# Recommender tower on one core: a tile's packing issued by SP and ScalarE, with the two sample halves kept apart

**Profile.** The page is one execution under the profiler, slowest core; times in us unless marked ns, Lnnn a source line. Parts: engine busy times, 40 slices in busy tenths (PEclk is TensorE's granted clock), DMA queues, the critical chain, the costliest instruction groups (busy, mean ns, idle before and its releaser), DMA issues.

```text
span 490.4 us, 16651 instructions
## 1 busy us (share of the span) xinstructions
PE 355.2 (72%) x7480; PEld 254.9 (52%) x7480; DVE 265.0 (54%) x504; ACT 156.0 (32%) x221; POOL 338.2 (69%) x320
## 2 busy tenths in 40 slices
PE   0675245885986698999876798999959475765882
PEld 0664235775664475766744667577535242423341
DVE  3687699965552978583636966666240415041110
ACT  1428321322154334241453224233631322214020
POOL 5787878777777787787777878777777777740000
PEclk9879575566999879899997798999979595978797
DMA  6985231342333234323233322222312222221200
GB/s 193 411 316 173 85 127 23 73 102 67 56 78 65 77 86 101 90 71 62 64 55 100 87 42 56 39 37 38 62 32 41 36 38 35 39 46 23 52 1 0
DMA packets 63480, 38.95 MB, mean 79 GB/s; under 512 B 51505, under 2 KB 58417, under 8 KB 63281
## 3 DMA queue, kind: packets, MB, share of 16 engines
q1 hardware_dynamic: 51732, 34.80, 24.2%
q0 software_dynamic: 9984, 2.58, 6.0%
q10 hardware_dynamic: 1692, 0.51, 0.4%
HBM read 26.79 MB, written 0.13 MB: 55 GB/s over the span
## 4 chain that ended last, share of the span: by engine, by line
PE 35%; SPq 18%; DVE 13%; ACT 10%; DMA 8%; issue 8%; POOL 6%; another core or an unknown queue 0%; DVEq 0%; ACTq 0%; POOLq 0%
SPq L344 17%; PE hid_ps L686 16%; PE look_ps L658 7%; PE gram_ps L677 7%; POOL emb L412 6%; DVE onehot L446 5%; DMA ids_bc<-ids_dram 4%; PE mid_ps L714 4%; ACT z_both L817 3%; ACT gram L768 3%; DVE z_both L507 2%; DVE turned L550 2%; ACT looked L787 1%; DMA z_both<-dense 1%; DVE w_sb L614 1%
## 5 line engine op out<-in xcount | busy, mean ns | idle before, releaser
L412 POOL DMA_INDIRECT emb<-tbl,gidx x312 | 337.5, 1082 | 97.4 <-issue 93.0
L686 PE MATMUL hid_ps<-w_sb,z_both 127*128 127x512 f16 x528 | 134.5, 406 | 17.9 <-DVE z_both L507 17.1
L658 PE MATMUL look_ps<-parts,onehot 125*128 125x64 f16 x1836 | 82.5, 212 | 67.3 <-DVE onehot L446 56.8
L658 PEld LDWEIGHTS look_ps<-parts,onehot 125*128 125x128 f16 x1836 | 76.8, 111 | 79.0 <-issue 35.4
L446 DVE TENSOR_SCALAR onehot<-ids_bc,rows 125x2048 f16<-125x2048 f16 (+1 forms) x144 | 92.9, 696 | 21.5 <-PE look_ps L658 15.1
L686 PEld LDWEIGHTS hid_ps<-w_sb,z_both 127*128 127x128 f16 x528 | 50.9, 103 | 78.2 <-DVE z_both L507 17.9
L677 PE MATMUL gram_ps<-turned 32*64 32x50 f16 x4096 | 56.8, 201 | 28.9 <-ACT gram L768 24.1
L507 DVE SCALAR_TENSOR_TENSOR z_both<-z_both 127x1408 f16<-127x1408 f32 x16 | 26.0, 1625 | 94.6 <-ACT z_both L817 94.6
L768 ACT ACTIVATE gram<-gram_ps 114x784 f32<-114x784 f32 x64 | 52.5, 820 | 60.2 <-PE gram_ps L677 56.8
L677 PEld LDWEIGHTS gram_ps<-turned 32*64 32x64 f16 x4096 | 45.4, 110 | 41.9 <-ACT gram L768 27.5
L787 ACT ACTIVATE looked<-look_ps 128x1024 f16<-128x1024 f32 (+1 forms) x28 | 26.7, 954 | 111.5 <-PE look_ps L658 111.5
(11 more groups left out here) (42 smaller groups left out, 118.8 us busy)
## 6 DMA issues: line engine op xcount, KB each, us to landing
ids_bc<-ids_dram SPq DMA_DIRECT2D x28, 512.0 KB
emb<-tbl,gidx POOLq DMA_INDIRECT x312
z_both<-gram SPq DMA_DIRECT2D x31, 121.0 KB
z_both<-w SPq DMA_DIRECT2D x1, 2816.0 KB
z_both<-gram SPq DMA_DIRECT2D x31, 90.8 KB
z_both<-gram SPq DMA_DIRECT2D x155, 6.2 KB
z_both<-gram SPq DMA_DIRECT2D x31, 60.5 KB
gram<-small SPq DMA_DIRECT2D x2, 512.0 KB, 4.9
```

Of the source, the lines that this page charges most:

```text
L412: pool.indirect_dma_start(emb[:, T % TPC, f, :], None, big[f], bass.IndirectOffsetOnAxis(ap=gidx[:, T, f:f + 1], axis=0)).then_inc(gathere ...
L658: last = nc.tensor.matmul(bank[:, half, at:at + width], onehot[0:TP, at_ring, i, t * TILE:(t + 1) * TILE], moving.rearrange("p i s d -> p ...
L686: return nc.tensor.matmul(hid_ps[:, :], z_parts[0:KP, T % 2, x, k, :], w1_sb[0:KP, k, w, :], start=(i == 0), stop=(i == L1_MM - 1))
```

**Old kernel.**

| what | value |
|---|---|
| time, median of 3 runs | 492.59 us (492.17 to 493.05) |
| the profiled execution: its time, its span | 492.17 us, 490.4 us |
| busy: PE, DVE, ACT, POOL | 355.2, 265.0, 156.0, 338.2 us |
| chain that ended last: PE, issue on SP's queue, DVE, ACT | 35%, 18%, 13%, 10% |
| 312 gathers: busy, idle before them | 337.5 us (mean 1082 ns), 97.4 us, of it 93.0 with nothing waited for |
| DMA queue q1 (SP): packets, share of 16 engines | 51,732, 24.2% |
| packets under 512 B, of 63,480 | 51,505 |

**Task.**

```python
e = stack([tbl_f[ids[:, f]] for f in range(50)], axis=1)      # [2048, 50, 16]
gram = einsum('bid,bjd->bij', e, e)
z = gram[:, I, J]                                             # i < j: 1225 products
h = concatenate([z, dense_ctx], axis=1)                       # 1241
h = maximum(h @ W_top1 + b_top1, 0)                           # 512
h = maximum(h @ W_top2 + b_top2, 0)                           # 256
y = h @ W_top3                                                # 1
```

**Patch.** SP issues the nine pieces of the first sample half of every tile and the dense features; ScalarE issues the nine of the second half at the end of its slot (in the drain loop, behind the split of the tile before). `z` gets a dimension for the half ahead of the column, so that a piece is one run of up to 11 x 64 numbers per partition on both sides, and the dense features are laid out on the host to match. ScalarE's split reads `z` in the old order through strides; VectorE's split becomes two instructions, one for each half.

```diff
-        z = z_both[:, 0, :].rearrange("p (i k b) -> p i k b", i=2, b=TILE)
+        z = z_both[:, 0, :].rearrange("p (i a k b) -> p i a k b", i=2, a=TWO, b=COLS)
...
             r0, nr, c0, ncol, p0, k0 = piece
-            return (z[p0:p0 + nr, T % 2, k0:k0 + ncol, a * COLS:(a + 1) * COLS],
-                    gram[a * STEP + r0:a * STEP + r0 + nr, T % 2, c0 * COLS:(c0 + ncol) * COLS]
-                    .rearrange("p (j b) -> p j b", b=COLS))
+            return (z[p0:p0 + nr, T % 2, a, k0:k0 + ncol, :].rearrange("p k b -> p (k b)"),
+                    gram[a * STEP + r0:a * STEP + r0 + nr, T % 2, c0 * COLS:(c0 + ncol) * COLS])
+        def products(T):
+            return z[0:KP, T % 2, :, :, :].rearrange("p a k b -> p k a b")
+        def halves(T, x):
+            return z_parts[0:KP, T % 2, x, :, :].rearrange("p k (a b) -> p k a b", a=TWO)
...
-            def pack(T, sides=range(TWO)):                       # SP
+            def pack(T):
...
-                for a in sides:
-                    for piece in PIECES:
-                        out, src = piece_of(piece, T, a)
-                        sp.dma_start(out, src).then_inc(packed[T % 2], 16)
-                sp.dma_start(z[DENSE_P:KP, T % 2, 0:DENSE_K, :],
-                             dense[:, :, T * TILE:(T + 1) * TILE]).then_inc(dense_in[T % 2], 16)
+                for piece in PIECES:
+                    out, src = piece_of(piece, T, 0)
+                    sp.dma_start(out, src).then_inc(packed[T % 2], 16)
+                sp.dma_start(z[DENSE_P:KP, T % 2, :, 0:DENSE_K, :].rearrange("p a k b -> p a (k b)"),
+                             dense[:, T, :, :]).then_inc(dense_in[T % 2], 16)
...
                 dve.wait_ge(z_hi, T + 1)
-                nc.vector.scalar_tensor_tensor(z_parts[0:KP, T % 2, 1, :, :], z[0:KP, T % 2, :, :], ZSCALE,
-                                               z_parts[0:KP, T % 2, 0, :, :], ALU.mult, ALU.subtract)\
-                    .then_inc(z_split, 1)
+                for a in range(TWO):
+                    last = nc.vector.scalar_tensor_tensor(halves(T, 1)[:, :, a, :], products(T)[:, :, a, :], ZSCALE,
+                                                          halves(T, 0)[:, :, a, :], ALU.mult, ALU.subtract)
+                last.then_inc(z_split, 1)
...
+            def pack(T):                                         # ScalarE
+                if T >= 2:
+                    act.wait_ge(z_split, T - 1)
+                if T == 0:
+                    act.wait_ge(w1_ready, 1)
+                act.wait_ge(gram_copied, EVACS * (T + 1))
+                for piece in PIECES:
+                    out, src = piece_of(piece, T, 1)
+                    act.dma_start(out, src).then_inc(packed[T % 2], 16)
...
-                nc.scalar.activation(z_parts[0:KP, T % 2, 0, :, :], z[0:KP, T % 2, :, :], ACT.Copy, scale=ZSCALE)\
-                    .then_inc(z_hi, 1)
+                nc.scalar.activation(halves(T, 0), products(T), ACT.Copy, scale=ZSCALE).then_inc(z_hi, 1)
...
                     if g == 4 and T >= 2:                        # ScalarE, slot(T)
                         split_products(T - 2)
+                if T >= 1:
+                    pack(T - 1)
...
                 split_products(T - 1)                            # ScalarE, drain loop
-                if T == NTILES - 1:
-                    ...
+                pack(T)
                 for g in range(L2_STEP):
                     copy_mlp(T - 1, g)
```

More of the change, by code:

```diff
@@ L384, in _ @@
                     pack(T - 1)
-            pack(NTILES - 1, (0,))
+            pack(NTILES - 1)
             for first, end in ((0, NTILES - 1), (NTILES - 1, NTILES)):
@@ L616, in _ @@
                     dve.wait_ge(w1_lo, 1)
-                    nc.vector.memset(z[96:128, :, TOP:ONE_K, :], 0.0)
-                    nc.vector.memset(z[96:128, :, ONE_K, :], 1.0).then_inc(w1_ready, 1)
+                    for a in range(TWO):
+                        nc.vector.memset(z[96:128, :, a, TOP:ONE_K, :], 0.0)
+                        last = nc.vector.memset(z[96:128, :, a, ONE_K, :], 1.0)
+                    last.then_inc(w1_ready, 1)
             first = (NCH - 1) * TPC
@@ L941 @@
     w1 = np.concatenate([a["W_top1"], np.zeros((1, HID1), np.float32), a["b_top1"].reshape(1, HID1)])[at]
-    dense = a["dense_ctx"].reshape(NTILES, Q, EVACS, SLOTS, TWO, ND).transpose(5, 0, 4, 2, 1, 3)\
-        .reshape(DENSE_R, DENSE_K, B)
+    dense = a["dense_ctx"].reshape(NTILES, Q, EVACS, SLOTS, TWO, DENSE_R, DENSE_K).transpose(5, 0, 4, 6, 2, 1, 3)\
+        .reshape(DENSE_R, NTILES, TWO, DENSE_K * COLS)
     by_chunk = ids[:, SMALL].reshape(NCH, CHUNK, NS).transpose(0, 2, 1).reshape(NCH * NS, CHUNK)
```

**After the run.** New time over old: 1.0282, so slower.

The changed kernel takes 511.53 us (median of 12 runs, 502.65 to 515.84), the kernel before 492.38 us (12 runs, 490.29 to 494.3): slower, by a ratio of 1.0282 with a 95% interval of 1.0237 to 1.0328. That ratio is of undisturbed runs alone, the quicker ones of a kernel whose runs lie far apart, so it is smaller than that of the medians, 1.039. The profiled execution is the longest of the twelve, 515.84 us; its span is 513.2 us, 22.8 us longer than that of before. What its trace loses is thus somewhat more than the usual loss.

A forecast was written before the change was run, and what follows sets the result against it. The unchanged gathers, whose last one lands just before tile 15, were taken to limit the gain to about 2.0 us; some 1.4 of it was expected, 492.6 - 1.4 = 491.2 us, range 488.8 to 495.2.

The forecast's parts named there:

- A gain of 7.4 us a tile from SP's shorter packing: SP's packing: nine issues instead of eighteen save 7.4 us, given back in slots where SP is on the chain.
- ScalarE's issuing may hold TensorE by 2 to 3 us in the slots with lookups, against which the gain from SP prevails: Slot ends: 7.4 us of issuing precede ScalarE's PSUM copies; TensorE waits perhaps 2 to 3 us for the first.
- The strongest way to the other side: a hold of 3 us in four slots, 497.2 us: Last four lookup slots: 12 us held, 7.4 returned, tile 15 starts 4.6 us later; slower by over 0.2%: 0.25.
- In the drain the issuing costs nothing: Drain: ScalarE's issuing falls under the first layer, 8.59 us at 434.23, and costs nothing.
- The gathers bound the gain to 2.0 us: Tile 15: last gather leaves transposes ending at 442.1, dot products begin at 444.15; the end gains about 2.0 us at most.
- The long runs are given nothing: Packing transfers: longer runs leave fewer packets, but an issue stays near 0.8 us, so no gain is counted.

**Why the prediction was wrong.**

The main cause of the loss: ScalarE's nine DMA issues at the end of each slot, 7 to 8 us in one piece, stand ahead of its copy of the first quarter of the next tile's dot products out of PSUM, and TensorE can't write the next quarter until that copy is made; the matmuls behind the wait then run slower. Ten idle copies of 6.6 us at the same place, with all packing left to SP, took the kernel from 493.4 to 510.4 us by the medians (501.6 us in the quickest of four runs); the same nine issues spread in twos and threes over the next slot brought the changed kernel from 511.5 to 487.7 us. A second part came with the same issues by another way that stays open: in two of the eight slots from the packing of tile 3 to that of tile 11, 12.0 of the 30.4 us were lost while TensorE waited only 0.4 us a slot for copies and ran its matmuls in handfuls with nothing to wait for.

**A gain of 7.4 us a tile from SP's shorter packing.** Nine issues took 6.7 us, and VectorE's waits for sample bits fell from 23.4 to 8.7 us. But the time came back only in the two slots in which those bits are waited for (from the packing of tile 2 to that of tile 3 30.1 us instead of 33.9, from tile 6 to tile 7 32.2 instead of 34.9), not tile by tile. And at the end nothing is left of it that the runs can tell: with the new layout and SP packing both halves the kernel took 488.7 us (ratio to before 0.9905), with the issues shared and spread 487.7 us (0.9904).

**ScalarE's issuing may hold TensorE by 2 to 3 us in the slots with lookups, against which the gain from SP prevails.** This is the step that failed. The mechanism was named and the right copies were seen to stand behind the issues, and the wait itself wasn't too small: in the eight slots TensorE waited 19.2 us for the copies, 2.4 us a slot (before 7.9 us). Three things were wrong. First, the sum: seven of the eight slots have lookups, and 2 to 3 us in each is 14 to 21 us by the prediction's own estimate, while the saving set against it comes in two slots only. Second, a term put at nothing: the wait drags the clock. Behind a wait of 3.92 us six first-layer matmuls took 2.74 us instead of 1.47, at a granted clock of 0.50 instead of 1.00; over the eight slots TensorE was busy 13.8 us longer with the same matmuls, 5.5 of it in the two slots with the handfuls. With the idle copies, where there are no handfuls, it was 9.6 us longer, so a wait alone does it. Third, another term put at nothing: TensorE idled 10.6 us more on its own issue. Against these stand 5.3 us less of waiting for VectorE's comparisons; together they make the 30.4 us.

The room could be read before: the second quarter of the dot products followed the first after 5.1 us, and 7.4 us of issues don't fit into it. By that difference the estimate of 2 to 3 us comes out; what it costs beyond itself doesn't.

**The strongest way to the other side: a hold of 3 us in four slots, 497.2 us.** The right mechanism, with too small a size: the four last slots with lookups lost 12.4 us net, not 4.6, and the three before them and slot 12 lost 18.0 us more. The kernel ended at 511.5 us, outside the range of 488.8 to 495.2.

**In the drain the issuing costs nothing.** Held as far as the traces tell: from tile 11's packing to the end 124.2 us against 126.4 before. The comparison isn't clean, since before 2.75 us of it were spent waiting for gathers at tile 15. With the same sharing in the old layout it was 121.5 us, with SP packing both halves and no hold in the drain 122.3 us.

**The gathers bound the gain to 2.0 us.** The mechanism held, the number didn't, since the change moved the bound itself. In the kernel with the spread issues tile 15's dot products began 0.05 us behind VectorE's transposes, which had waited for the last gathers; but they began at 435.6 us, not at 442.1, because gathers took 1061 ns on average there instead of 1082, 6.5 us less over the 312.

**The long runs are given nothing.** Wrong: with the layout alone the kernel is 0.95% faster (488.7 us). An issue fell from 0.82 to 0.74 us, the gathers by 10.9 us in sum (1047 ns each instead of 1082). Packets under 512 B went from 51,505 to 8,784. Whether the gathers gain from the fewer packets or from VectorE's split in two shorter instructions stays open; both came with the layout. How much they gain differs by kernel: with the layout 1047, 1061 and 1074 ns on average, without it 1080 to 1087, one execution each.

That an engine's own instructions stand behind its DMA issues agrees with the Trainium skill, "PSUM — Partial Sum Buffer", section "Engine vs sequencer instructions", by which ScalarE's queue is strictly first in, first out: the copy at 294.43 us began 0.10 us after the last of the nine issues (286.12 + 8.21). And the Trainium skill's "DMA: Bandwidth & Descriptors", section "Issuing engines are not separate DMA queues", says that issuing from several engines saves only the time of issuing, as all run on the same 16 DMA engines. Nothing here speaks against it: the kernels of the new layout with SP issuing all and with the issues shared and spread took 488.7 and 487.7 us, no difference beyond the noise.

**What to carry to other kernels.**

DMA issues are work for the engine that makes them, invisible in its busy time: ScalarE was 32% busy and still had no 7 us in one piece to give at the end of a slot. Before moving issues to an engine, find the next thing that others wait for on it and how soon they want it, and place the issues in parts no longer than that room. Price a wait of TensorE at more than its length, since the matmuls behind it may run at the lower clock: with the idle copies, 20.2 us more of waiting came with 9.6 us more of busy time. And multiply an estimated wait by the slots that have it before setting it against a saving.

**What the runs showed of the hardware.**

- A wait of 3.4 to 3.9 us of TensorE was followed by matmuls of 0.46 us each (2.74 us for six) instead of 0.25 (1.47 us). The granted clock was 1.00 (2.4 GHz) from 290 to 294 us of the changed kernel and 0.50 (1.2 GHz) from 296.3 to 301.0. The same 2.74 us, again at 0.50 (345.92 to 348.40), came behind a quarter of 6.2 us that ran in handfuls.
- TensorE at times ran only four or five small matmuls in each 0.75 us with nothing to wait for, 64 in 6.2 us instead of 0.69. In the changed kernel the two longest such stretches, with 4.3 and 3.9 us of idle time, began while SP and ScalarE both issued DMAs and ended 1.6 and 1.9 us after ScalarE's last issue. In the kernel with the old layout and the same sharing it was in part so. With SP issuing all in the new layout there were many idle times of up to 0.5 us at dot products, 6.7 us in sum (3.0 before), so two issuing queues aren't needed for the short ones. With idle copies in place of issues it was 1.6 us. The cause wasn't found.
- With the same packing pieces (121 kB the largest) in one run for each partition, not up to eleven, SP's issues were 0.08 us shorter on average, and the unrelated gathers of GpSimd 8 to 35 ns shorter on average than in the kernel before, by kernel. Whether the runs or VectorE's shorter instructions did the latter is open.
